# Attention, two layer norms and a graph product in one kernel: another order of its first and last steps, and u's power alone at the end

## What was changed

It has five parts. The powers of u are taken alone for batches 58 to 63 (and those of t for 60 to 63), so that neither waits for the other. The end, from step 61 on, has another order on all engines; the loop ends one step earlier. The first five steps have another order on all engines. The first K product waits part by part for its operands. The rings of probabilities and related tiles grow from 3 to 4 buffers, those of statistics, t, x1 and u from 4 to 8.

```diff
-    XR, PR, VR, BR, SR, OR = 4, 3, 8, 8, 4, 4
+    ALONE = B - 6
+
+    XR, PR, VR, BR, SR, OR = 4, 4, 8, 8, 8, 4
...
+            def t_power(b):
+                pool.wait_ge(t_moments, b + 1)
+                nc.gpsimd.tensor_tensor(tu_rstd[:, b % 8, 0], tu_mv[:, b % 8, 0, 1:2], minus_half[:, 0:1],
+                                        ALU.pow).then_inc(tu_rstd_made, 1)
+
+            def u_power(b):
+                pool.wait_ge(u_moments, b + 1)
+                nc.gpsimd.tensor_tensor(tu_rstd[:, (b + LATE) % 8, 1], tu_mv[:, (b + LATE) % 8, 1, 1:2], minus_half[:, 0:1],
+                                        ALU.pow).then_inc(u_rstd_made, 1)
...
             x_t_high(0)
             x_t_low(0)
+            x_t_high(1)
+            x_t_low(1)
             add_beta(0)
-            x_t_high(1)
+            x_t_high(2)
             add_beta(1)
-            x_t_low(1)
-            x_t_high(2)
+            add_beta(2)
             x_t_low(2)
             normalise_probs(0, 0)
             normalise_probs(1, 0)
...
-            for t in range(5, B - 2):
+            for t in range(5, B - 3):
...
+            o_power(61)
+            normalise_probs(0, 63)
+            t_power(60)
+            normalise_probs(1, 63)
+            bias_x1(60)
+            o_power(62)
+            t_power(61)
+            t_power(62)
+            o_power(63)
             add_beta(63)
...
+            u_power(58)
             bias_x1(61)
-            tu_power(62)
-            o_power(63)
+            u_power(59)
+            t_power(63)
             bias_x1(62)
-            tu_power(63)
             bias_x1(63)
-            tu_power(64)
-            tu_power(65)
+            u_power(60)
+            u_power(61)
+            u_power(62)
+            u_power(63)
...
             def normalise_u(b):
-                act.wait_ge(tu_rstd_made, b + LATE + 1)
+                if b < ALONE:
+                    act.wait_ge(tu_rstd_made, b + LATE + 1)
+                else:
+                    act.wait_ge(u_rstd_made, b - ALONE + 1)
...
             def k_or_q(u, m):
                 p = u // 2
-                if u < 2:
-                    pe.wait_ge(lo_made, u + 1)
-                pe.wait_ge(xt_lo_made, p + 1)
+                gates = {}
+                if u == 0 and m == 0:
+
+                    gates = {0: [(hi_made, 1), (xt_hi_made, 1)], KC: [(xt_lo_made, 1)], 2 * KC: [(lo_made, 1)]}
+                elif u == 1:
+                    pe.wait_ge(lo_made, 2)
+                if u > 0:
+                    pe.wait_ge(xt_lo_made, p + 1)
...
+            pe.wait_ge(kq_made, 1)
+            k_or_q(2, 0)
             pe.wait_ge(v_made, 1)
             values_of(1)
-            pe.wait_ge(kq_made, 1)
-            k_or_q(2, 0)
+            k_or_q(2, 1).then_inc(kq_done, 1)
             pe.wait_ge(v_made, 2)
             values_of(2)
-            k_or_q(2, 1).then_inc(kq_done, 1)
...
+            pe.wait_ge(ot_lo_made, 64)
+            aggregate(61)
+            pe.wait_ge(u_made, 61)
+            transform(61)
             pe.wait_ge(yt_lo_made, 62)
             aggregate(62)
-            pe.wait_ge(u_made, 61)
-            transform(61)
+            pe.wait_ge(u_made, 62)
+            transform(62)
             pe.wait_ge(yt_lo_made, 63)
             aggregate(63)
-            pe.wait_ge(u_made, 62)
-            transform(62)
             pe.wait_ge(u_made, 63)
             transform(63)
```

The order of VectorE at the very end:

```diff
+            o_statistics(63)
+            u_aggregate(58)
+            o_aggregate(63)
             u_statistics(60)
-            t_aggregate(62)
-            u_aggregate(60)
             y_low_part(61)
-            o_statistics(63)
+            u_aggregate(59)
             normalise_t(62)
-            o_aggregate(63)
             scale_o(63)
             add_x(63)
+            t_statistics(63)
+            t_aggregate(63)
+            y_low_part(62)
             add_x1(61)
-            t_statistics(63)
-            u_statistics(61)
-            t_aggregate(63)
-            u_aggregate(61)
-            y_low_part(62)
             normalise_t(63)
             add_x1(62)
+            u_aggregate(60)
+            u_statistics(61)
+            y_low_part(63)
+            u_aggregate(61)
             u_statistics(62)
+            add_x1(63)
             u_aggregate(62)
-            y_low_part(63)
-            add_x1(63)
             u_statistics(63)
             u_aggregate(63)
```

## What the kernel has to compute

```python
# x: (64, 128, 256), adj: (128, 128); D = 256, 8 heads of 32
def layer0(x, w_qkv, w_proj, b_proj, gamma, beta, mask):
    q, k, v = split_heads(x @ w_qkv)
    attn = softmax(where(mask == 0, -inf, q @ k.T * 32 ** -0.5))
    o = (attn @ v) @ w_proj + b_proj
    return o + (o - mean(o)) * rsqrt(var(o) + 1e-5) * gamma + beta

def layer1(x, adj, weight, bias):
    return einsum('nm,bmd->bnd', adj, x) @ weight + bias

t = x + layer0(x, ..., mask=adj)
x = layernorm(t)
u = x + layer1(x, adj, weight, bias)
out = layernorm(u)
```

## Where the time went without the edit

| | |
|---|---|
| time, median of 3 | 450.0 us (449.83 to 450.34) |
| profiled execution | 448.11 us, span 446.3 us |
| PE busy | 424.2 us, 95% of the span |
| ScalarE (ACT) busy | 398.0 us, 89% |
| VectorE (DVE) busy | 395.1 us, 89% |
| GpSimd (POOL) busy | 361.9 us, 81% |

### Its profile

The page is one execution under the profiler, slowest core; times in us unless marked ns, Lnnn a source line. Parts: engine busy times, 40 slices in busy tenths (PEclk is TensorE's granted clock), DMA queues, the critical chain, the costliest instruction groups (busy, mean ns, idle before and its releaser), DMA issues.

```text
span 446.3 us, 14888 instructions
## 1 busy us (share of the span) xinstructions
PE 424.2 (95%) x4824; PEld 388.8 (87%) x4824; DVE 395.1 (89%) x1957; ACT 398.0 (89%) x1542; POOL 361.9 (81%) x458
## 2 busy tenths in 40 slices
PE   8799999999999999999999999999999999998743
PEld 8688899999999999999999999999999999997633
DVE  4789999999999999999999999999999999999872
ACT  4898999999999999999999999999999999999731
POOL 3868888888888888888888888888888888887632
PEclk9999999999999999999999999999999999999995
DMA  8610222211212221121222212212221111000001
GB/s 243 207 48 3 72 61 73 72 50 60 73 49 63 72 73 57 53 73 51 71 62 73 73 45 66 65 57 62 72 73 52 34 50 50 24 15 25 25 26 35
DMA packets 24688, 27.96 MB, mean 63 GB/s; under 512 B 2210, under 2 KB 20516, under 8 KB 24612
## 3 DMA queue, kind: packets, MB, share of 16 engines
q1 hardware_dynamic: 24612, 27.01, 19.8%
HBM read 18.61 MB, written 8.39 MB: 61 GB/s over the span
## 4 chain that ended last, share of the span: by engine, by line
PE 84%; DVE 4%; ACT 4%; POOL 4%; issue 2%; DMA 1%; SPq 1%; POOLq 0%; DVEq 0%; ACTq 0%
PE v_bank L760 21%; PE kq_bank L760 18%; PE w_bank L760 9%; PE s_bank L788 9%; PE oy_bank L806 7%; PE oy_bank L825 6%; PE kq_bank L796 6%; PE v_bank L796 6%; ACT probs L302 2%; PE w_bank L816 2%; POOL probs L178 1%; POOL tu_rstd L201 1%; DMA beta_b<-in_L_gnn_ln_beta 1%; DVE s_bank L530 1%; ACT probs_t L319 1%
## 5 line engine op out<-in xcount | busy, mean ns | idle before, releaser
L302 ACT ACTIVATE probs<-s_bank,neg_max 128x128 f32<-128x128 f32 x512 | 185.9, 388 | 1.2 <-DVE neg_max L530 1.2
L178 POOL TENSOR_TENSOR probs<-probs,row_inv 128x512 f32<-128x512 f32 x128 | 131.8, 1040 | 25.8 <-DVE row_inv L538 22.7
L530 DVE CUSTOM_DVE_ANT_0 s_bank<-s_bank,block_add 128x128 f32<-128x128 f32 x512 | 132.8, 311 | 3.1 <-PE s_bank L788 3.0
L302 ACT ACTIVATION_READ_ACCUMULATOR probs<-s_bank,neg_max 128x1 f32 x512 | 117.2, 229 | 0.0
L530 DVE DVE_READ_ACCUMULATOR2_ANT neg_max<- 128x1 f32 x512 | 71.7, 140 | 0.0
L201 POOL TENSOR_TENSOR tu_rstd<-tu_mv,minus_half 128x2 f32<-128x2 f32 x66 | 46.2, 700 | 25.9 <-DVE tu_mv L589 25.4
L575 DVE TENSOR_SCALAR x<-t_sb,tu_mv,tu_rstd 128x256 f32<-128x256 f32 x64 | 49.7, 776 | 15.6 <-POOL tu_rstd L201 15.6
L208 POOL TENSOR_TENSOR o_rstd<-o_mv,minus_half 128x1 f32<-128x1 f32 x64 | 35.8, 560 | 22.4 <-DVE o_mv L554 22.4
L760 PE MATMUL kq_bank<-xt_hi,wqkv_hi 128*128 128x256 f32 x252 | 51.8, 287 | 1.6 <-POOL xt_lo L190 1.5
L760 PE MATMUL kq_bank<-xt_hi,wqkv_lo 128*128 128x256 f32 x252 | 50.6, 282 | 0.0
L760 PE MATMUL kq_bank<-xt_lo,wqkv_hi 128*128 128x256 f32 x252 | 50.3, 282 | 0.0
(11 more groups left out here) (94 smaller groups left out, 1203.9 us busy)
## 6 DMA issues: line engine op xcount, KB each, us to landing
xt_in<-in_x_cols SPq DMA_DIRECT2D x32, 256.0 KB, 2.7
x_in<-in_x SPq DMA_DIRECT2D x32, 256.0 KB, 2.9
result<-out_sb SPq DMA_DIRECT2D x64, 128.0 KB, 1.7
wqkv<-in_L_gnn_w_qkv SPq DMA_DIRECT2D x3, 256.0 KB, 4.6
wproj<-in_L_gnn_w_proj SPq DMA_DIRECT2D x1, 256.0 KB, 5.1
wgnn<-in_L_gnn_weight SPq DMA_DIRECT2D x1, 256.0 KB, 7.1
beta_b<-in_L_gnn_ln_beta SPq DMA_DIRECT2D x1, 128.0 KB, 4.9
gamma_b<-in_L_gnn_ln_gamma SPq DMA_DIRECT2D x1, 128.0 KB, 5.5
```

The source lines that it names most:

```text
L178: nc.gpsimd.tensor_tensor(p, p, row_inv[:, b % SR, 2 * i:2 * i + 2, :, None].to_broadcast([128, 2, KC, N]), ALU.mult).then_inc(normed[i], 1)
L302: last = nc.scalar.activation(probs[:, b % PR, j, c], s_bank[j][:, c * N:c * N + N], ACT.Exp, bias=neg_max[:, b % SR, j, c:c + 1], scale=- ...
L530: last = nc.vector.tensor_tensor_reduce(out=s, in0=s, in1=block_add[:], scale=-SCALE, scalar=HUGE, op0=ALU.add, op1=ALU.min, accum_out=neg ...
```

## Forecast, written ahead of the run

The prediction took TensorE to bound the long middle, so only the two ends could move: 450.0 - 1.2 (head) - 1.0 - 1.7 + 0.5 - 0.7 (tail) = 445.9 us, range 443.5 to 448.4 us.

## Timing with the edit

New time over old: 0.9839, so faster.

The changed kernel takes 442.54 us (median of 4 runs, 441.87 to 443.14) against 449.91 us for the kernel before beside it: a ratio of 0.9839, 95% interval 0.9815 to 0.9864, or 7.4 us faster. The profiled executions are 5.0 us apart (448.11 and 443.14 us), since that of after is the slowest of its four runs and that of before a quick one; stages are therefore compared from marks inside the traces. One execution further down, the profiled one of the larger rings alone, was in a slow state (1396 us, where the nine others took 447.3 to 449.6 us) and is left out.

A forecast was written before the change was run, and what follows sets the result against it.

The forecast's parts named there:

- the transform of batch 62 ahead of the last aggregation: End, TensorE: at the low clock it costs another 1.3 us, named only in the strongest way to slower.
- the loop: Long middle: bound by TensorE without idle time, left as it is but for one step fewer; larger rings given nothing.
- the last power without u: End: powers start after t's moments without waiting for u's, 1.0 us less for the last one.
- the moments of batch 63: End, VectorE: they no longer wait behind the joint power and normalisation of batch 62, 1.7 us less.
- the rest between 415 and 428 us: Tail: other reordering in this stretch, 0.7 us less.
- gave back 0.5 us: Tail: additional GpSimd instructions cost 0.5 us, set against the gains.
- the way to slower: End: separate powers and late beta addition on GpSimd, transform 62 at low clock, head unchanged: 451.2 us; chance of slower 0.06.
- 1.2 us less was forecast: Head: of TensorE's 1.5 us wait on xt_lo, which should go, 1.2 us is counted as gain.
- the reading of the new GpSimd order: Head: first addition of beta, which waited 4.4 us for its DMA, no longer stands ahead of x's second pair.
- ScalarE nearly full: Head: ScalarE and GpSimd nearly full, so only 1.2 us of the 1.5 us wait is counted.
- The first K product by parts: Head: almost nothing, since warm-up transposes hold TensorE and the last operand was ready at 6.03 us, before the product's 6.41 us.

The follow-up runs named there:

- the new end alone: Changed kernel with the first five steps and first K product of the kernel before; new end, split powers and larger rings stay: 440.22 us, ratio 0.9816.
- the last batches swapped alone: Kernel before with TensorE's transform of batch 62 ahead of aggregation 63, and VectorE's low part of y 63 right after u's sum of 62: 446.73 us, ratio 0.9950.

## Looking back

### Why the prediction was right on the sign and wrong on the size

**The cause.** The gain comes from the new order of the end, from step 61 on. With the new end, the split powers and the larger rings, but the old start, the kernel took 440.22 us against 448.5 us for the kernel before beside it, 8.3 us less (ratio 0.9816, interval 0.9788 to 0.9844), while the whole change gave 7.4 us (0.9839). The split powers alone (448.25 us) and the larger rings alone (ratio 0.9992, 0.9975 to 1.0009) gave nothing that can be measured. The new start alone took 450.35 us, 1.9 us more than before.

Three steps of the forecast failed: it took the transform of batch 62 ahead of the last aggregation for a cost, where it is a gain; it put the last steps ahead of 415 us, and the loop, at nothing; and it had the start gain where it loses.

**The end was mis-sized, 2.9 us for 5.9.** The forecast took 1.0 us for the last power without u, 1.7 us for the moments of batch 63, 0.7 us for the rest between 415 and 428 us, and gave back 0.5 us. From the scores of batch 62 on, the traces before and with the new end alone show 38.3 and 32.5 us, in three stages with nearly equal shares:

- From the scores of batch 62 to the attention of batch 63: 17.47 to 15.73 us. The forecast had 0.7 us for reordering between 415 and 428 us, and close to that is what lies there, 0.4 us. The other 1.3 us come before 415 us, between the scores of batch 62 and those of batch 63 (5.94 to 4.60 us), and were put at nothing: TensorE had waited 0.96 us for the low part of o in front of an aggregation and 0.25 us for t, and the new order puts a transform and a transposition, which were ready, into that time. For the 0.4 us: in the chain of the kernel before, an output's normalisation on ScalarE (419.97 us, 0.51 us), just behind a joint power (419.23 us), stands ahead of a copy of transposed probabilities and of the high part of o of batch 62; in the new order it comes after that high part. Splitting the powers leaves the stage as it was (17.61 us), so the split does not make it by itself; which move makes how much was not tried.
- From there to the aggregation of batch 63: 10.53 to 8.55 us (8.06 us in the changed kernel). The mechanism was the right one: the moments of batch 63 stood behind the joint power and the normalisation of batch 62, and came at 431.03 us; in the changed kernel they come at 428.72 us, 2.3 us sooner, where the forecast had 1.7 us. From the sum t to its normalisation the changed kernel takes 1.78 us and not 2.53 us, 0.75 us for the forecast's 1.0; but the normalisation itself takes 0.82 us and not 0.41 us, beside a GpSimd addition that starts at 432.48 us, and with some 0.2 us ahead of t that is the 0.5 us given back. So these terms, 1.0 + 1.7 - 0.5 = 2.2 us, are close to the 2.0 and 2.5 us seen. Splitting the powers in the old order accounts for 0.7 us of it in its trace and changes the time by nothing that can be measured (448.25 against 448.5 us), since u's sum and statistics still stand ahead of t's moments on VectorE. The new order with the joint powers kept was not run, so what the split adds to it is open.
- From the aggregation to the transform of batch 63: 4.08 to 2.08 us. The forecast did not see this one. It even named the transform of batch 62 ahead of the last aggregation as a cost of 1.3 us in the way to slower (whose 451.2 us do not follow from the terms named there). TensorE had waited 3.31 us for that aggregation, so the transform fits into the wait; and VectorE no longer keeps the low part of y behind u of batch 62. With these two swaps alone the kernel before took 446.73 us against 448.96 us: 2.2 us less. There the transform ran at the low clock and cost the last aggregation 0.55 us, not 1.3 us.

**The start had the wrong sign: 1.2 us less was forecast, 1.9 us more was measured.** The step that failed here is the reading of the new GpSimd order. It looked only at the first addition of beta, which indeed no longer stands ahead of the second pair of x: the K product that had waited 1.5 us for it starts right after the scores, at 10.22 us. But the same diff moves the addition for batch 2 ahead of the low part of the third pair and of the first normalisations of the probabilities. It needs the second load of x. That load landed at 15.5 us, GpSimd waited 3.05 us, TensorE waited 4.0 us for the probabilities and then ran until about 25 us at the lower of its two clocks. With this single instruction put behind the normalisations the kernel took 439.44 us, 0.9797 of before, about 1.9 us better than the change as it was made. The forecast's own 1.2 us did not come even then: batch 6 starts its scores at 46.32 us, 0.3 us ahead of the 46.59 us with the old start, and 439.44 against 440.22 us is within the two intervals. The wait of 1.5 us that went was not worth its length some steps later. The forecast also called ScalarE nearly full there, where it was busy 7.8 of the 10 us from 10 to 20 us.

**The first K product by parts was given almost nothing.** No run tried it by itself. The reason given, that the warm-up transposes hold TensorE until its operands are ready, held in the kernel before but not in the changed one: there the transposes were quicker, and the product started at 5.43 us, ahead of the low part of the weights, for which it waited 0.25 us inside (until 6.21 us). Before, it started at 6.4 us. It does not carry on reliably: the scores of batch 0 start at 9.56 us in the changed kernel, but with the same start at 10.16 us where only the start is new, against 10.23 us before and 10.04 us where only the end is new.

**The loop was given nothing and gave about 1 us.** A step (batches 20 to 50) takes 6.447 us in the kernel before, 6.433 us with the new end alone and 6.427 us in the changed kernel, at the same instructions and with TensorE busy throughout: 0.7 to 1.0 us over some 50 steps. The three kernels with both the larger rings and the new end have the shorter step (6.427 to 6.433 us), the four without them have 6.447 us. Larger rings alone gave 448.74 against 448.96 us (0.9975 to 1.0009), which neither shows nor excludes them as the reason. This stays open. Step 61, which the new order takes out of the loop, gives another 0.45 us: the scores of batch 62 follow those of 61 after 6.00 us, not 6.44 us.

### What to carry to other kernels

When a pipeline empties, look at each engine's own order: an instruction that waits blocks all those behind it that are ready, and here filling a 3.3 us wait with the work queued behind it was worth more (2.2 us) than making one of the waited-for instructions separate (nothing measurable). At the start, check for every instruction that moves forward what it waits for itself, its DMA above all: work that has slack (an addition needed three steps later) must not stand ahead of work that feeds the busiest engine. Before splitting a joint wait, look at what stands ahead of the part that one waits for: here the split without a reordering paid nothing.

### What was not expected of the hardware

The second load of x took 7.06 us from its issue to its landing in the changed kernel, where the median of the 32 loads of that tensor is 2.9 us. It is no outlier at the start: the loads of x issued in the first 20 us took 4.8 to 7.0 us in the kernel before and 3.9 to 8.7 us in the changed one, with a DMA share of 0.83 between 10 and 20 us in both. That the loads slow one another is likely and not shown. The chain of the changed kernel, start and duration:

```profile
7.41 0.96 SPq L148
8.41 7.06 DMA x_in<-in_x
15.48 0.07 issue
15.55 0.72 POOL xb L235
```

The same 24 warm-up transposes took different times although the clock shown is 1.00 in both. The stretch from 5.0 to 5.5 us (length, TensorE busy and count, clock, DMA share, GB/s) before:

```profile
5.00:5.50 0.50, 0.50 (x4) 1.00 0.91 232
```

and in the changed kernel:

```profile
5.00:5.50 0.50, 0.50 (x8) 1.00 1.17 383
```

The transposes start some 0.21 us apart at first and about 0.12 us apart later, in the changed kernel from about 4.7 us on and before only from about 6.2 us on. So the first few microseconds of a trace can hold a change of TensorE's pace that the clock row does not show, and its moment is no property of the new start: with the last batches swapped alone, whose start is that of the kernel before, the transposes were quick too, and the first product waited 0.19 us for the low part of the weights and started at 6.12 us. So of the 1 us by which the changed kernel's first product starts earlier, about 0.3 us comes with the quicker transposes alone, and the rest needs the wait by parts as well.
